# Scale and shift of batches 2 to 15 moved from VectorE and ScalarE to GpSimd, two batches ahead

## What was changed

For batches 2 to 15 `affine` runs on GpSimd alone, four `tensor_scalar` instructions a batch, as soon as the batch two earlier is turned; batches 0 and 1 stay on VectorE and ScalarE. GpSimd's queue is now `affine(j + 2)`, `negative_means(j)`, `over_deviations(j - 1)` for each `j`, written out instead of looped. TensorE waits on the new semaphore `aff_p`.

```diff
+            def affine(j):                         # GpSimd
+                q = j % 2
+                pool.wait_ge(turned, C * (j - 1))
+                for c in range(C):
+                    nc.gpsimd.tensor_scalar(slot(T0 + q, c), slot(OUT0 + j, c), abb[:, 0, c, j:j + 1], abb[:, 1, c, j:j + 1],
+                                            ALU.mult, ALU.add).then_inc(aff_p, 1)
...
-            negative_means(0, 0)
-            negative_means(1, 1)
-            over_deviations(0, 0)
-            with pool.Fori(1, B // 2) as pair:
-                for q in range(2):
-                    negative_means(pair * 2 + q, q)
-                    over_deviations(pair * 2 + q - 1, 1 - q)
+            pool.wait_ge(coef_done, 2)
+            for j in range(B):
+                if j + 2 < B:
+                    affine(j + 2)
+                negative_means(j)
+                if j:
+                    over_deviations(j - 1)
...
             with act.Fori(2, B - 3, 2) as j0:      # ScalarE
                 for q in range(2):
-                    affine(j0 + q + 1, 1 - q)
                     rows(j0 + q, q)
                     final(j0 + q - 1, 1 - q)
-            affine(B - 1, 1)
...
             with dve.Fori(0, (B - 4) // AHEAD) as r:   # VectorE
                 for u in range(AHEAD):
                     j, q = r * AHEAD + 2 + u, u % 2
-                    affine(j + 1, 1 - q)
                     rows(j, q, 2 + u, r)
                     final(j - 1, 1 - q)
-            affine(B - 1, 1)
...
             def turn(pair, q, first=False):        # TensorE
-                pe.wait_ge(aff_v, through(AFF_DVE, pair, q))
-                pe.wait_ge(aff_a, through(AFF_ACT, pair, q))
+                if first:
+                    pe.wait_ge(aff_v, sum(AFF_DVE[:q + 1]))
+                    pe.wait_ge(aff_a, C * (q + 1) - sum(AFF_DVE[:q + 1]))
+                else:
+                    pe.wait_ge(aff_p, C * (j - 1))
```

More of the change, by code:

```diff
@@ L148, in build @@
         loaded_row = [sem(f"loaded_row{q}") for q in range(RING)]
-        aff_v, aff_a = sem("aff_v"), sem("aff_a")
+        aff_v, aff_a, aff_p = sem("aff_v"), sem("aff_a"), sem("aff_p")
         turned = sem("turned")
@@ L157, in build @@
         AFF_DVE = (2, 3)
-        AFF_ACT = tuple(C - a for a in AFF_DVE)
         RECIP_AT = 3
@@ L163, in build @@
         BY_CHUNK = 3
-        def through(shares, pairs, q):
-            return sum(shares) * pairs + sum(shares[:q + 1])
         def ring(j):
@@ L234, in _ @@
             for j in range(2):
-                sp.wait_ge(aff_v, through(AFF_DVE, 0, j))
-                sp.wait_ge(aff_a, through(AFF_ACT, 0, j))
+                sp.wait_ge(aff_v, sum(AFF_DVE[:j + 1]))
+                sp.wait_ge(aff_a, C * (j + 1) - sum(AFF_DVE[:j + 1]))
                 load_rows(j + AHEAD, j + AHEAD)
@@ L315, in _, with negative_means @@
                                         ALU.add).then_inc(coef_done if e == E - 1 else spread_step, 1)
-            def negative_means(j, q):
+            def affine(j):
[4 more added lines that the diff above has]
+                                            ALU.mult, ALU.add).then_inc(aff_p, 1)
+            def negative_means(j):
+                q = j % 2
                 pool.wait_ge(summed, C * (j + 1))
-                if not (isinstance(j, int) and j < 2):
+                if j >= 2:
                     pool.wait_ge(fin_done, FIN_DVE * (j - 1))
@@ L323, in negative_means, with over_deviations @@
                 nc.gpsimd.tensor_tensor(nm[q][:, :], s1[q][:, :], minus_share[:, :], ALU.mult).then_inc(nm_done, 1)
-            def over_deviations(j, q):
+            def over_deviations(j):
+                q = j % 2
                 pool.wait_ge(nm_done, j + 1)
                 pool.wait_ge(rs_done, j + 1)
-                if not (isinstance(j, int) and j < 2):
+                if j >= 2:
                     pool.wait_ge(fin_a, FIN_ACT * (j - 1))
@@ L427, in _, with affine @@
             nc.scalar.activation(std[:, :, :], var[:, :, :], ACT.Sqrt, bias=eps[:, 0:1]).then_inc(std_done, 1)
[L429 to L436, removed]
+            def affine(j):
+                for c in range(AFF_DVE[j], C):
+                    nc.scalar.activation(slot(T0 + j, c), slot(OUT0 + j, c), ACT.Identity,
+                                         bias=abb[:, 1, c, j:j + 1], scale=abb[:, 0, c, j:j + 1]).then_inc(aff_a, 1)
             def final(j, q):
@@ L472, in _ @@
             act.wait_ge(coef_done, 1)
-            affine(0, 0, first=True)
-            affine(1, 1, first=True)
+            affine(0)
+            affine(1)
             rows(0, 0)
-            act.wait_ge(coef_done, 2)
-            affine(2, 0)
             rows(1, 1)
@@ L639, in link, with affine @@
                 dve.wait_ge(coef_step, count[0])
[L641 to L647, removed]
+            def affine(j):
+                for c in range(AFF_DVE[j]):
+                    nc.vector.tensor_scalar(slot(T0 + j, c), slot(OUT0 + j, c), abb[:, 0, c, j:j + 1],
+                                            abb[:, 1, c, j:j + 1], ALU.mult, ALU.add).then_inc(aff_v, 1)
             dve.wait_ge(top1_done, B)
@@ L719, in _ @@
             rows(0, 0, 0, 0, before=False)
-            dve.wait_ge(coef_done, 2)
-            affine(2, 0)
             rows(1, 1, 1, 0)
```

## What the kernel has to compute

```python
# x, adj: (16, 512, 512) f32; expert_w: (4, 512, 512)
scores  = x.mean(axis=1) @ router_w + router_b
top1    = argmax(scores, axis=-1)                  # one expert per batch
support = einsum('bnh,bhk->bnk', x, expert_w[top1])
out     = einsum('bnm,bmk->bnk', adj, support)
mean, var = per expert and feature, over all rows of all its batches
y = (out - mean[top1]) * rsqrt(var[top1] + 1e-5) * bn_gamma[top1] + bn_beta[top1]
result = layernorm(x + relu(y), axis=-1)           # eps 1e-5
```

## Baseline

| what | value |
|---|---|
| device time, median of 3 | 460.14 us (460.13 to 460.38) |
| span of the profiled execution | 458.6 us |
| VectorE busy | 370.2 us, 81% |
| ScalarE busy | 255.4 us, 56% |
| GpSimd busy | 96.0 us, 21% |
| TensorE matmul busy | 410.3 us, 89% |

### Profiler output for the unedited kernel

How to read it: one execution, slowest core, us unless ns; L and a number is a source line. 1 busy time by engine, 2 the same in 40 slices (tenths; PEclk the granted TensorE clock), 3 DMA queues, 4 the chain that set the end, 5 groups by cost and what they waited for, 6 DMA issues and landing times.

```text
span 458.6 us, 7186 instructions
## 1 busy us (share of the span) xinstructions
PE 410.3 (89%) x1890; PEld 342.2 (75%) x1890; DVE 370.2 (81%) x856; ACT 255.4 (56%) x509; POOL 96.0 (21%) x110
## 2 busy tenths in 40 slices
PE   7799899999999999999999999999999984465471
PEld 6588688888888888888888888888888884464461
DVE  4868968787877878787878787877773889999996
ACT  4525454545454545454454636263643359999995
POOL 3443404040404030312213030404000021111111
PEclk9989999999999999999999999999999998867856
DMA  7735634435252425252626161525022976999968
GB/s 221 238 101 189 262 111 164 144 131 178 96 183 91 183 91 183 91 189 86 202 78 229 54 254 56 225 79 196 0 91 103 354 263 215 379 388 406 365 238 311
DMA packets 28315, 85.07 MB, mean 186 GB/s; under 512 B 2064, under 2 KB 2064, under 8 KB 24592
## 3 DMA queue, kind: packets, MB, share of 16 engines
q1 hardware_dynamic: 23952, 68.18, 41.0%
q0 software_dynamic: 4352, 16.78, 10.5%
HBM read 68.18 MB, written 16.78 MB: 185 GB/s over the span
## 4 chain that ended last, share of the span: by engine, by line
PE 71%; DVE 10%; ACT 7%; issue 4%; DMA 4%; SPq 1%; ACTq 1%; POOLq 0%; DVEq 0%; POOL 0%
PE bank L751 23%; PE bank L753 23%; PE bank L752 23%; ACT router_w_rows L450 3%; DVE arena L703 3%; PE bank L858 2%; DMA gamma_beta<-beta_dram 2%; ACT arena L434 2%; DMA arena<-w_dram 2%; DVE xlo L499 2%; DVE arena L646 1%; DVE junk L545 1%; DMA arena<-x_dram 1%; ACT junk L450 1%; DVE arena L716 1%
## 5 line engine op out<-in xcount | busy, mean ns | idle before, releaser
L751 PE MATMUL bank<-ahi,xhi 128*128 128x512 f32 x256 | 102.5, 400 | 4.0 <-DVE tlo L531 2.1
L753 PE MATMUL bank<-ahi,xlo 128*128 128x512 f32 x256 | 100.3, 392 | 0.0
L752 PE MATMUL bank<-alo,xhi 128*128 128x512 f32 x256 | 100.2, 392 | 0.0
L751 PE MATMUL bank<-thi,whi 128*128 128x512 f32 x240 | 93.4, 389 | 0.0
L753 PE MATMUL bank<-thi,wlo 128*128 128x512 f32 x240 | 93.4, 389 | 0.0
L752 PE MATMUL bank<-tlo,whi 128*128 128x512 f32 x240 | 93.4, 389 | 0.0
L379 ACT ACTIVATE thi<-bank 128x512 fp32r<-128x512 f32 x64 | 38.0, 597 | 74.2 <-PE bank L753 73.6
L369 ACT ACTIVATE whi<-arena 128x512 fp32r<-128x512 f32 x60 | 32.9, 620 | 71.6 <-DMA arena<-w_dram 71.6
L858 PE MATMUL bank<-ident,arena 128*128 128x128 f32 x256 | 44.7, 349 | 31.2 <-ACT arena L434 25.2
L531 DVE TENSOR_TENSOR tlo<-bank,thi 128x512 fp32r<-128x512 f32 x64 | 43.8, 688 | 32.4 <-ACT thi L379 32.4
L499 DVE TENSOR_TENSOR xlo<-arena,xhi 128x512 fp32r<-128x512 f32 x64 | 46.3, 780 | 26.1 <-ACT xhi L347 21.8
(11 more groups left out here) (89 smaller groups left out, 543.4 us busy)
## 6 DMA issues: line engine op xcount, KB each, us to landing
arena<-x_dram SPq DMA_DIRECT2D x30, 1024.0 KB, 5.2
arena<-w_dram POOLq DMA_DIRECT2D x16, 1024.0 KB, 5.8
arena<-adj_t_dram SPq DMA_DIRECT2D x14, 1024.0 KB, 4.8
out_dram<-arena SPq DMA_DIRECT2D x13, 1024.0 KB, 7.1
out_dram<-arena SPq DMA_DIRECT2D x12, 256.0 KB, 2.5
arena<-x_dram SPq DMA_DIRECT2D x8, 256.0 KB, 5.2
arena<-adj_t_dram SPq DMA_DIRECT2D x8, 256.0 KB, 5.3
router_w_rows<-router_wt_dram SPq DMA_DIRECT2D x1, 1024.0 KB, 7.4
```

What stands on the lines that cost most here:

```text
L751: nc.tensor.matmul(dst, shi, mhi, start=start, stop=False)
L752: nc.tensor.matmul(dst, shi, mlo, start=False, stop=False)
L753: return nc.tensor.matmul(dst, slo, mhi, start=False, stop=stop)
```

## On the chip

The kernel now needs 1.4% less time.

The kernel takes 453.16 us after the change, against 460.26 us before (medians of four runs each). The ratio on record is 0.9855, 95% interval 0.9841 to 0.987. It is 7.1 us faster, where 466 us, slower, was forecast.

A forecast was written before the change was run, and what follows sets the result against it. VectorE and GpSimd, partly taking turns in the second stage, were to bound the kernel at 5.5 us a batch, 0.5 us over 5.0: +6.5 us for 13 batches, about 1 us back at the end, 466 us, range 450 to 484.

The forecast's parts named there:

- The pace before: Second stage before the change: VectorE, busy 10.00 of 10 us, sets about 5.0 us a batch; ScalarE nearly full, 9.86.
- The undisturbed sizes: Second stage after the change, undisturbed: VectorE keeps 4.1 us a batch; GpSimd needs 4.2 us, at 0.8 us a chunk.
- the price of the two engines side by side: Second stage: `final` and GpSimd's chunks take turns, GpSimd's batch grows 1.5 us, VectorE's to about the same; 5.5 us taken.
- The sign: GpSimd's small products: 0.50 us beside `final` against 0.31 for the other, so the two engines seem to delay each other.
- The end: Last batches: GpSimd has no `affine` left there, so about 1 us comes back.
- The prediction's way to the other side: Second stage: GpSimd's chunk 0.6 us, free overlap, VectorE's 4.1 us sets the pace, near 449 us; chance of faster 0.29.

## Afterwards

### Why the prediction was wrong

**The pace before.** The prediction said that VectorE, 10.00 us busy in 10, sets the pace of the second stage at 5.0 us a batch, with ScalarE nearly as full. That was right, and ScalarE counted fully: with only VectorE's scale-and-shift chunks (`affine`) moved to GpSimd the kernel took 459.08 us, with only ScalarE's moved 464.18 us, against 460.1 us before. Taking work off both is what made the change worth something.

**The undisturbed sizes.** A GpSimd chunk was put at 0.8 us. The first four take 3.01 us together, 0.75 each, and the mean is 0.85. What stays on VectorE, `rows` (relu, sum with x) and `final` (the normalization), was put at 4.1 us a batch; the last two batches, beside which GpSimd has no chunks, follow each other in 3.88 us. That the mean pace became 4.05 us, so near 4.1, is partly luck: in the repeating pattern it is 4.13 us (24.77 us for six batches by the starts of `final`), which is the 3.88 us and about 0.26 us of disturbance.

**The step that failed** was the price of the two engines side by side. The prediction took the 0.50 us against 0.31 us of GpSimd's small products as a sign that `final` and GpSimd's chunks delay each other, let them take turns, added 1.5 us to GpSimd's batch and two or three waits of 0.8 us to VectorE's, and settled at 5.5 us a batch. Measured, the three `final` chunks grew from 1.45 to 1.71 us on average in the repeating pattern, and GpSimd's four chunks from 3.01 to about 3.4 us. The sign was misread: it was said that the product of 0.50 us runs beside `final` and the other does not, but before the change both do:

```profile
406.74 1.49 DVE L716 TENSOR_SCALAR arena<-arena,row_stats  x3
...
407.09 0.28 POOL L323 TENSOR_TENSOR row_stats<-row_stats,minus_share 128x4 f32<-128x4 f32 x1 [4.51 <-DVE arena L703]
...
407.33 0.50 POOL L330 TENSOR_TENSOR row_stats<-row_stats 128x4 f32<-128x4 f32 x1
```

Beside `rows`, in the kernel after the change, each takes 0.19 us. So beside `final` one loses 0.1 and the other 0.3 us, and neither loses as much as one `final` chunk takes (0.48 us); what a run of long chunks costs cannot be read from that.

Two things kept the price low. The first is where the chunks fall: the prediction set all of them against `final`, but GpSimd's two small products stand between one run of four chunks and the next, a run has ended or ends within 0.5 us when `final` starts, and the next starts 0.8 to 1.0 us later. About 1 us of a run of 3.4 lies beside `final`, the rest beside `rows`, which shows no loss (0.64 us a chunk after, 0.65 before). The second is the order: when GpSimd's run was held to start right behind the start of `final` in every batch, the three `final` chunks took 1.75 us, 0.30 more than alone.

Where GpSimd's run was under way first, the price was much of what the prediction feared. In the kernel after the change `final` then took 2.41 and 2.45 us, twice, in its first batches. With only ScalarE's chunks moved, GpSimd started 0.2 us ahead of VectorE's own `affine`, whose three chunks took 2.20 us instead of 1.49, and the kernel was 4 us slower than before the change. What that order would cost the full change in every batch is not shown; with 2.41 us each time an estimate is 3.88 + 0.96 = 4.8 us a batch, still under 5.02; with the 2.85 us that a single batch of another run took it would be 5.3 us, close to the prediction's 5.5.

The Trainium skill's page SBUF — State Buffer, section "Who interferes with whom", says that a VectorE `tensor_scalar` in a two-port mode and GpSimd lock each other out, and that the order of issue decides who waits. The traces agree that the order matters: `final` took 2.41 us with GpSimd's run ahead of it, and 1.75 us in the run that held GpSimd's chunks 0.19 us behind it. They do not show a wait of a whole instruction in the second case: 0.30 us was lost, and a GpSimd chunk alone takes 0.75 us; GpSimd lost in both orders, its four chunks taking 3.50 and 3.70 us instead of 3.01.

**The end.** About 1 us was to come back in the last batches, since GpSimd has no `affine` there. About 0.4 us did: by the first small products the batches from 2 to 13 follow each other in 4.07 us on average, the last two in 3.83 and 3.88 us. What the prediction left out works the other way. While a batch loads and stores 1024 KB each, its 2.1 MB would need about 418 GB/s at 5.02 us a batch and 518 GB/s at 4.05 us (an estimate from these sizes and paces); the transfers reached 408 GB/s before and after. Before the change they had caught up by the end (230 GB/s from 434 to 444 us). After it they were at 407 GB/s or more from 406 to 436 us, and the last stores were still behind. Arithmetic ends 11.6 us earlier, the span only 7.3 us. With four of the stores left out the kernel after the change took 449.0 us instead of 453.16; the kernel before the change did not gain by it (459.91 against 460.1 us).

**The main cause, then:** VectorE and ScalarE, both full at 5.02 us a batch, lost about 1.2 us of work a batch each, GpSimd had room for it (1.49 us busy of 10 before, 9.55 after), and the pace fell to 4.05 us, 11.7 us over twelve batches. About 4 us of it is given back because the stores now set the end, and 7.1 us are left.

The prediction's way to the other side, about 449 us with VectorE's 4.1 us setting the pace, was nearest to what happened, but it asked for a 0.6 us chunk and a free overlap, which it did not need (the chunk took 0.85 us, with a little disturbance), and it had no limit by the transfers.

### What to carry to other kernels

When two engines are both full, test moving work off each alone before pricing a move off both: here one alone gave 1 us, the other cost 4 us, and both gave 7 us. A price for two engines that disturb each other needs the phase: look up what each will be doing when the moved work becomes ready, and which of them will be under way first. After a speed-up, add up the bytes per batch against the rate that the transfers have reached; the last stores may take back what the engines gained.

### What the runs showed of the hardware

A one-input `tensor_scalar` of 128 x 512 f32 with per-partition operands takes 0.75 us on GpSimd (eight in 6.02 us, most beside `rows`, the last while VectorE stood idle), against 1.33 us for the two-input sum of the same size there and about 0.5 us on VectorE. Which engine starts its run first decides how much VectorE loses: three `tensor_scalar` chunks, 1.45 us alone, took 2.41 us with GpSimd's run 0.46 us ahead, 2.85 us with it 0.05 us ahead, and 1.75 us when they started 0.19 us ahead of it. GpSimd's four chunks lost in all three, with 3.50, 3.53 and 3.70 us instead of 3.01. Beside `rows` (one operand in PSUM, one in SBUF) neither lost anything that shows: the `rows` chunks keep their 0.64 us, GpSimd's its 0.75. Loads and stores mixed reached 408 GB/s on this one core in a stretch of 10 us, before and after the change, and no more.
